# Other DRAM layouts for the gated rows, Y, the first result and the output of a two-layer convolution kernel

**Trace summary.** The page is one execution under the profiler, slowest core; times in us unless marked ns, Lnnn a source line. Parts: engine busy times, 40 slices in busy tenths (PEclk is TensorE's granted clock), DMA queues, the critical chain, the costliest instruction groups (busy, mean ns, idle before and its releaser), DMA issues.

```text
span 9995.8 us, 191789 instructions
## 1 busy us (share of the span) xinstructions
PE 8258.1 (83%) x68304; PEld 4608.4 (46%) x68304; DVE 5332.2 (53%) x7025; ACT 3765.6 (38%) x5412; POOL 3657.0 (37%) x2637
## 2 busy tenths in 40 slices
PE   1999999995587879788888879788888889788895
PEld 0444444442454545455454545454554545454441
DVE  2222222221476667566666667575666667575651
ACT  0110111110254445444444445444444545444440
POOL 2211222220244444444444444444444444444430
PEclk5999999997699999999999999899999999999995
DMA  9455555552257999999999999999999999999999
GB/s 84 68 101 101 96 87 88 88 94 51 51 145 183 239 230 250 230 240 236 237 236 233 240 231 247 232 239 229 238 242 230 239 234 246 233 239 232 235 287 226
DMA packets 1508589, 1916.01 MB, mean 192 GB/s; under 512 B 105408, under 2 KB 1155136, under 8 KB 1499392
## 3 DMA queue, kind: packets, MB, share of 16 engines
q1 hardware_dynamic: 1507712, 1904.62, 82.9%
HBM read 1130.35 MB, written 774.05 MB: 191 GB/s over the span
## 4 chain that ended last, share of the span: by engine, by line
issue 40%; POOL 24%; PE 5%; DMA 2%; DVE 2%; ACT 1%; SPq 1%; POOLq 0%; DVEq 0%; ACTq 0%
POOL gs L853 14%; POOL y L848 7%; POOL xn L842 3%; DMA yt<-Y 2%; PE dw L1164 2%; PE front L1123 1%; DVE cw L987 1%; SPq L757 1%; PE front L1133 1%; PE pd L1183 0%; DVE f L1016 0%; PE pd L1179 0%; DVE g L1038 0%; PE mid L1149 0%; DMA xin<-xs 0%
## 5 line engine op out<-in xcount | busy, mean ns | idle before, releaser
L1164 PE MATMUL dw<-ct,cw 128*128 128x363 f16 x18432 | 3292.1, 327 | 0.0
L853 POOL TENSOR_TENSOR gs<-g,gs 128x1090 f16<-128x1090 f32 x768 | 1822.9, 2374 | 2858.2 <-ACT gs L929 2858.2
L1164 PEld LDWEIGHTS dw<-ct,cw 128*128 128x128 f16 x18432 | 1704.9, 100 | 1384.2 <-issue 519.4
L554 PE MATMUL psC<-xn,c_Wc 128*128 (+1 forms) x9216 | 2042.0, 384 | 132.5 <-DVE img L493 88.9
L1038 DVE TENSOR_TENSOR g<-dw,g 128x363 f32<-128x363 f32 x2304 | 1200.6, 529 | 871.4 <-PE dw L1164 779.2
L923 ACT ACTIVATE g<-mid,c_w1g 128x363 f32<-128x363 f32 x2304 | 1175.2, 557 | 1171.5 <-PE mid L1149 1116.0
L848 POOL TENSOR_TENSOR y<-unfolded,y 128x512 f16<-128x512 f32 x768 | 1035.0, 1371 | 1252.6 <-ACT y L917 1252.6
L554 PEld LDWEIGHTS psC<-xn,c_Wc 128*128 128x128 f16 x9216 | 902.4, 98 | 1260.6 <-issue 132.5
L929 ACT ACTIVATE gs<-g 128x1090 f16<-128x1090 f32 x768 | 852.7, 1110 | 1352.0 <-DVE g L1038 1351.8
L987 DVE TENSOR_TENSOR cw<-c_tabs,c_cmask 128x1024 f16<-128x1024 f16 x768 | 1294.6, 1686 | 0.0
L1179 PE MATMUL pd<-yt,c_W 128*64 128x512 f16 x3072 | 530.8, 428 | 608.0 <-DMA yt<-Y 599.6
(11 more groups left out here) (98 smaller groups left out, 5576.5 us busy)
## 6 DMA issues: line engine op xcount, KB each, us to landing
Gd<-gs SPq DMA_DIRECT2D x768, 545.0 KB, 6.5
gt<-Gd SPq DMA_DIRECT2D x768, 545.0 KB, 9.2
ct<-Y SPq DMA_DIRECT2D x384, 562.0 KB, 9.3
Y<-y SPq DMA_DIRECT2D x192, 1056.0 KB, 16.8
yt<-Y SPq DMA_DIRECT2D x768, 264.0 KB, 9.1
img<-in_x SPq DMA_DIRECT2D x32, 2048.0 KB, 24.5
raw<-in_x SPq DMA_DIRECT2D x64, 1024.0 KB, 18.1
xs<-img SPq DMA_DIRECT2D x32, 2048.0 KB, 18.9
```

Of the source, the lines that this page charges most:

```text
L554: last = nc.tensor.matmul(psC[:, p, :], a["Wc"][:, wi, si * 4 + kw, :], view(xn[b][:], di * (RP + 2) * FR_W + (c * 4 + si) * FR_W + kw, [[ ...
L853: nc.gpsimd.tensor_tensor(gs[S % 3][:, 1], g[S % 2][:], gs[S % 3][:, 0], ALU.subtract).then_inc(glo, 1)
L1164: last = nc.tensor.matmul(dw[:, b, 0:NB], cw[S % 3][:, wi, q, :], view(ct[G % 3][:], s * Y1W + b * NB + (q // 2) * TP + q % 2, [[1, NB]]), ...
```

**Timings so far.**

| | us |
|---|---|
| three runs | 10016.69, 11151.87, 10013.4 |
| median of the three | 10016.69 |
| the profiled execution | 9997.92 |
| its span | 9995.8 |

**Computes.**

```
x = x + conv4x4(shifted(gn(x)), W(gates))      # layer 0, W from 33 small gates
x = gn(x);  h = conv1x1(x, w_in)               # layer 1, 64 -> 192 channels
h = irfft2(rfft2(h in 16x16 patches) * fft_w)
x1, x3, x5 = h*w1, depthwise3x3(h), depthwise5x5(h)
x = x_in + conv1x1([gelu(x1)*x3, gelu(x1)*x5, x1], w_out)
```

**Change tried.** Only the order of data in DRAM changes, with the access patterns and host tables that follow from it (the mask `cmask`, `sel`, the tables `tab`, `w1c`, `w3`, `wg`, `d_Bf`, and the host's reshape of the output). The work of PE, DVE, ACT and POOL is the same in number and shape.

- Gd is laid out in the order of `gt`: for each of 3 x 16 (third of channels, tile) the 128 rows of a `gt` load lie one after the other, GDR = 2*GW each.
- Y1 becomes [tile][channel group][16 rows of high and low parts]: the 128 rows of a `yt` load lie one after the other, and the 8 partitions of `ct` that come from one tile do.
- `y_store` becomes eight DMAs of 32 partitions (every other one) x 16 runs of 528 bytes, in place of two of 64 x 32.
- xs has the rows of a half channel sorted by row modulo 4, and its rows per partition are XP = 64*HW + 64 floats apart. `post` becomes eight DMAs of 64 x 16 rows in place of two of 64 x 64. `x_load` is one DMA of 128 x 4 runs of 2 KB, `residual_in` one DMA of 128 runs of 8 KB.
- The output has the same sorting, and `residual_out` is one DMA of 128 runs of 8 KB, all of it one contiguous megabyte. The host puts the output in order.

```diff
-Y1N = HID * 32 * Y1W
+Y1G = 16 * Y1W
+Y1P = NG * Y1G
+Y1N = 16 * Y1P
+GDR = 2 * GW
+XP = 64 * HW + 64
+XIM = P * XP
+def every_other(ap, off, dims, p0):
+    step = ap.ap[0][0]
+    return bass.AP(tensor=ap.tensor, offset=ap.offset + p0 * step + off, ap=[[2 * step, C // 2]] + [list(d) for d in dims])
...
 # post
-                    sp.dma_start(dram(xs, n * IM + par * HW, [[HW * HW, C], [2 * HW, RP], [1, HW]]),
-                                 view(img[b][:], 0, [[HW, RP], [1, HW]], C, C * par)).then_inc(img_out[b], 16)
+                    for h in range(2):
+                        for odd in range(2):
+                            sp.dma_start(dram(xs, n * XIM + h * C * XP + (2 * odd + par) * 16 * HW, [[XP, C], [HW, 16], [1, HW]]),
+                                         view(img[b][:], (32 * h + odd) * HW, [[2 * HW, 16], [1, HW]], C, C * par)).then_inc(img_out[b], 16)
...
 # x_load
-                for h in range(2):
-                    sp.dma_start(view(xin[:], 0, [[HW, 16], [1, HW]], C, C * h),
-                                 image_rows(a["xs"], n, h, 16 * qq, 16, 1)).then_inc(x_in, 16)
+                sp.dma_start(view(xin[:], 0, [[4 * HW, 4], [1, 4 * HW]]),
+                             dram(a["xs"], n * XIM + qq * 4 * HW, [[XP, P], [16 * HW, 4], [1, 4 * HW]])).then_inc(x_in, 16)
 # y_store
-                    sp.dma_start(dram(a["Y1"], (n % RING) * Y1N + k * C * Y1W + 1 + (16 * h + 8 * half + 1) * TP,
-                                      [[Y1W, C], [HID * Y1W, 32], [1, HALF // 2]]),
-                                 view(y[:], half * (HALF // 2), [[HALF, 32], [1, HALF // 2]], C, C * h)).then_inc(y_out[half], 16)
+                    for s in range(2):
+                        for part in range(2):
+                            sp.dma_start(dram(a["Y1"], (n % RING) * Y1N + k * 8 * Y1G + (2 * part + s) * Y1W + 1 + (16 * h + 8 * half + 1) * TP,
+                                              [[4 * Y1W, 32], [Y1P, 16], [1, HALF // 2]]),
+                                         every_other(y[:], part * HALF + half * (HALF // 2), [[2 * HALF, 16], [1, HALF // 2]],
+                                                     C * h + s)).then_inc(y_out[half], 16)
 # tiles
-                                                [[HID * Y1W, 32], [2 * Y1W, 4], [1, 2 * Y1W]])).then_inc(c_in[G % 3], 16)
+                                                [[Y1P, 16], [2 * Y1W, 8], [1, 2 * Y1W]])).then_inc(c_in[G % 3], 16)
 # gates_store
-                sp.dma_start(dram(a["Gd"], (n % RING) * GDN + (S // 2) * P * 4 * GW + (S % 2) * 2 * GW, [[4 * GW, P], [1, 2 * GW]]),
+                G = S // 2
+                sp.dma_start(dram(a["Gd"], (n % RING) * GDN + G // 8 * 16 * P * GDR + (G % 8 * 16 + S % 2) * GDR,
+                                  [[P * GDR, 16], [2 * GDR, 8], [1, GDR]]),
 # operands
-                sp.dma_start(gt[k][:], dram(a["Gd"], (n % RING) * GDN + k * P * 32 * GW + at * 32 * GW,
-                                            [[2 * GW, 16], [512 * GW, 8], [1, 2 * GW]])).then_inc(d_in[k], 16)
+                sp.dma_start(gt[k][:], dram(a["Gd"], (n % RING) * GDN + (k * 16 + at) * P * GDR,
+                                            [[8 * GDR, 16], [GDR, 8], [1, GDR]])).then_inc(d_in[k], 16)
-                                            [[Y1W, C], [HID * Y1W, 2], [1, 32 * TP]])).then_inc(d_in[k], 16)
+                                            [[8 * Y1W, 16], [Y1W, 8], [1, 32 * TP]])).then_inc(d_in[k], 16)
 # residual_in, residual_out
-                for h in range(2):
-                    sp.dma_start(view(res[i % 2][:], 0, [[HW, 16], [1, HW]], C, C * h),
-                                 image_rows(a["xs"], n, h, i, 16, 4)).then_inc(r_in, 16)
+                sp.dma_start(res[i % 2][:].rearrange("p a b -> p (a b)"),
+                             dram(a["xs"], n * XIM + i * 16 * HW, [[XP, P], [1, 16 * HW]])).then_inc(r_in, 16)
...
+                sp.dma_start(dram(a["out"], n * IM + i * P * 16 * HW, [[16 * HW, P], [1, 16 * HW]]),
+                             res[i % 2][:].rearrange("p a b -> p (a b)")).then_inc(r_out, 16)
...
```

More of the change, by code:

```diff
@@ L359, in prep @@
             def prep(n, b, m):
-                sp.wait_ge(img_out[b], OPEN + m * 32)
+                sp.wait_ge(img_out[b], OPEN + m * 128)
                 if not isinstance(n, int) or n:
@@ L382, in _ @@
             post(N - 1, 1)
-            sp.wait_ge(img_out[0], OPEN + 32 * (N // 2))
-            sp.wait_ge(img_out[1], OPEN + 32 * (N // 2))
+            sp.wait_ge(img_out[0], OPEN + 128 * (N // 2))
+            sp.wait_ge(img_out[1], OPEN + 128 * (N // 2))
         @block.gpsimd
@@ L654, in until @@
                 eng.wait_ge(s, value)
-        def image_rows(ap, n, h, row, rows, step):
-            return dram(ap, n * IM + (64 * h + row) * HW, [[HW * HW, C], [step * HW, rows], [1, HW]])
         def patch(part, s):
@@ L715, in _ @@
             sp.wait_ge(zpad, 3)
-            sp.sem_inc(r_out, OPEN * 64)
+            sp.sem_inc(r_out, OPEN * 32)
             def x_load(n, qq):
@@ L735, in tiles @@
                 for half in range(2):
-                    sp.wait_ge(y_out[half], (n * KC + G // 8 + 1) * 32)
+                    sp.wait_ge(y_out[half], (n * KC + G // 8 + 1) * 128)
                 sp.sem_inc(issued, 1)
-                sp.dma_start(ct[G % 3][:], dram(a["Y1"], (n % RING) * Y1N + G * 8 * Y1W,
-                                                [[HID * Y1W, 32], [2 * Y1W, 4], [1, 2 * Y1W]])).then_inc(c_in[G % 3], 16)
+                sp.dma_start(ct[G % 3][:], dram(a["Y1"], (n % RING) * Y1N + G * Y1G,
+                                                [[Y1P, 16], [2 * Y1W, 8], [1, 2 * Y1W]])).then_inc(c_in[G % 3], 16)
             def gates_store(n, S):
@@ L771, in residual_out @@
                 sp.sem_inc(issued, 1)
-                for h in range(2):
-                    sp.dma_start(image_rows(a["out"], n, h, i, 16, 4),
-                                 view(res[i % 2][:], 0, [[HW, 16], [1, HW]], C, C * h)).then_inc(r_out, 16)
+                sp.dma_start(dram(a["out"], n * IM + i * P * 16 * HW, [[16 * HW, P], [1, 16 * HW]]),
+                             res[i % 2][:].rearrange("p a b -> p (a b)")).then_inc(r_out, 16)
             def body(n, proj, after):
@@ L830, in _ @@
             residual_out(N - 1, 3)
-            sp.wait_ge(r_out, 32 * 4 * N + OPEN * 64)
+            sp.wait_ge(r_out, 16 * 4 * N + OPEN * 32)
         @block.gpsimd
@@ L882, in scale @@
                 act.wait_ge(co_set, n * 4 + qq + 1)
-                act.wait_ge(x_in, (n * 4 + qq + 1) * 32)
+                act.wait_ge(x_in, (n * 4 + qq + 1) * 16)
                 nc.scalar.activation(xin[:], xin[:], ACT.Identity, bias=co[:, 1:2], scale=co[:, 0:1]).then_inc(n32, 1)
@@ L914, in unfold_high @@
                 act.wait_ge(freed, slot_no(n, F, s) + 1)
-                until(act, y_out[s // 4], (n * KC + F - 1) * 32)
+                until(act, y_out[s // 4], (n * KC + F - 1) * 128)
                 for e in range(2):
@@ L1041, in project @@
                 dve.wait_ge(d_used[KC - 1], n * 16 + it + 1 + OPEN)
-                dve.wait_ge(r_in, (n * 4 + it // 4 + 1) * 32)
+                dve.wait_ge(r_in, (n * 4 + it // 4 + 1) * 16)
                 rows = view(res[it // 4 % 2][:], 2 * (it % 2) + it // 2 % 2, [[HW, 16], [4, 32]])
@@ L1242, in program @@
         a["ws"] = nc.dram_tensor("ws", (65536,), F32, kind="Internal").ap()
-        a["xs"] = nc.dram_tensor("xs", (N * C * HW * HW,), F32, kind="Internal").ap()
+        a["xs"] = nc.dram_tensor("xs", (N * XIM,), F32, kind="Internal").ap()
         a["Y1"] = nc.dram_tensor("Y1", (RING * Y1N,), F16, kind="Internal").ap()
@@ L1311, in _layouts @@
     d["d_id16"] = np.eye(P, dtype=np.float16)
-    d["d_cmask"] = (p[:, None] % 4 == np.arange(4)).astype(np.float16)
+    d["d_cmask"] = (p[:, None] // 2 % 4 == np.arange(4)).astype(np.float16)
     m = np.arange(32)
-    d["d_sel"] = ((p[:, None] % 4 == m % 4) & (p[:, None] % 32 // 8 == m // 8)).astype(np.float16)
+    d["d_sel"] = ((p[:, None] // 2 % 4 == m % 4) & (p[:, None] % 32 // 8 == m // 8)).astype(np.float16)
     order = _tile_order()
@@ L1325, in _layouts @@
     tab = np.stack([taps(L1_conv_w3, 3, 1), taps(L1_conv_w5, 5, 0)], -1)
-    tab = tab.reshape(NG, 4, 2, 16, 4, 32).transpose(3, 1, 0, 2, 4, 5).reshape(16, 1, 4, 2 * NG, 128)
-    d["tab"] = np.broadcast_to(tab, (16, 2, 4, 2 * NG, 128)).reshape(P, 2 * NG, 128)
+    tab = tab.reshape(NG, 4, 2, 16, 4, 32).transpose(3, 1, 0, 2, 4, 5).reshape(16, 4, 1, 2 * NG, 128)
+    d["tab"] = np.broadcast_to(tab, (16, 4, 2, 2 * NG, 128)).reshape(P, 2 * NG, 128)
     w1 = np.asarray(L1_conv_w1).reshape(HID)
-    d["w1c"] = w1.reshape(KC, C)[:, p // 2].T
+    d["w1c"] = w1.reshape(KC, C)[:, p // 4 * 2 + p % 2].T
     d["d_w1g"] = w1.reshape(NG, 4, 2)[:, p % 4].transpose(1, 0, 2).reshape(P, 2 * NG)
@@ L1334, in _layouts @@
     wx = d.pop("wout")[2 * HID * C:].reshape(KC, C, C).transpose(1, 0, 2)
-    d["w3"] = np.repeat(wx, 2, 0)
```

(8 more changed lines are left out.)

4 lines of the change are left out of this document (2 added, 2 removed).

**Effect.** New time over old: 0.9735, so faster.

The changed kernel takes 9757.4 us (median of four runs, 9741.9 to 9765.5) against 10016.7 before (median of three, 10013.4 to 10031.9): a ratio of 0.9735, 95% interval 0.9715 to 0.9755 (the quotient of these two medians, 0.974, lies in it). A fourth run of the kernel before, 11151.9 us, is left out of this: it is a slow execution, 11% above the others of the same kernel. The profiled execution's span is 9739.8 us, 256 less than the 9995.8 before.

A forecast was written before the change was run, and what follows sets the result against it. PE's own order of work plus 35 us of DMA per image bounds the loop, DMA the tail. Loop minus 179, last body 8, tail 52, first xin loads 4: minus 243 us, forecast 9760, range 9530 to 9990.

The forecast's parts named there:

- the head and middle stalls: PE's waits for operands at a loop body's head (18.7 us becomes 15.3) and in its middle (minus 2.4 us).
- the tail: After the steady loop, bound by DMA: 205 us becomes 153, minus 52 us.
- The place of the gain: Per image of the loop minus 12.8 us, mostly operand waits of PE behind Y stores; DMA share near 0.8.
- gt: Operand load whose packets come side by side; with yt, a projection step falls from 3.6 to 2.4 us.
- yt: Operand load beside gt, alternating between two places before; side by side it shares in minus 1.2 us per step.
- ct and the gates store: Load and store taken as unchanged; bounds minus 0.3 us for a ct, plus 1 us for a gates store.
- First result and output: Fewer, larger packets: residual loads and stores minus 2.2 us each; xin loads minus 1 us per image.
- Rival A: Packet order in DRAM does not matter, only size; gt and yt steps stay 3.6 us: 9930 us, chance 0.20.
- Y store at zero: Y store in eight DMAs stays at 14 us; bounds minus 2.2 to plus 7.6 us, taken as zero.
- The Trainium skill's rule: Advice against splitting the Y store: at 2.0 us per DMA, plus 12 us per store if nothing overlapped.
- Rival B: The Y store becomes dearer where PE stalls and takes back more than loads give: plus 320, 10310 us, chance 0.12.
- Rival C: DMA has so much room that PE never waits, in loop or tail: 9400 us, chance 0.10.

The follow-up runs named there:

- experiment 1: Changed kernel with the gated rows' layout put back (gates store, gt load, order of wg): 9855.4 us, ratio 0.983 to the kernel before.
- experiment 2: Changed kernel with Y's layout put back (Y store in two DMAs, ct, yt, host tables): 9706.7 us, ratio 0.968 to the kernel before.
- experiment 4: Kernel before with its Y store cut into eight DMAs, same addresses and packets: 10014.1 us, ratio 1.000.
- experiment 10: Changed kernel with the eight DMAs of each Y store issued one per unit slot: 9372.6 us, ratio 0.935 to the kernel before.
- experiment 12: Changed kernel with Y's layout as before and the Y store in eight DMAs issued one per unit slot: 9365.5 us, ratio 0.934.
- experiment 8: Changed kernel with the output alone put back to 512-byte runs, two DMAs each time: 9774.5 us, ratio 0.975 to the kernel before.
- experiment 7: Changed kernel with rows of the first result 32,768 bytes apart, without the 64 extra floats: 9764.2 us.

**Why the prediction came out, and which of its steps did not.**

The forecast was 9760 us and the measured time is 9757, minus 2.65% where minus 2.6% was forecast. Where the time is lost (the head and middle stalls behind Y stores, and the tail) was rightly read. That the number came within 3 us is luck, as two steps of the sum missed in opposite directions. Of its 243 us it gives 56 to the first result and the output, which measured 224. The other 187 it gives to cheaper operand loads at the head, in the middle, behind the other Y stores and in the tail; the gated rows and Y together measured 98 - 51 = 47.

- *The place of the gain*: right in the main. Per image minus 11.5 us (12.8 forecast), but made up otherwise: PE's waits for operands fell by 7.9 where 11.8 were forecast, its waits for ACT by 4.0 where the prediction has 1 for xin (and says that no edit touches the short waits in the front), and its busy time by 1.5 where nothing was forecast. The tail from the first residual load at 9586.7 to 9735 us 148 us (153 forecast), the head stall 12.5 to 14.8 (15.3 forecast), the middle one 7.8 (7.0), waits for operands 25.4 us per image (20 to 24). All else, the first and last bodies above all, gave some 30 us (256 of the span, less 161 of the 14 bodies, less 64 from the last gates store to the end) where 12 were forecast. The DMA share of an image fell to 0.89, and not to near 0.8.
- *gt*: the direction and its bound were right. The shortest landing fell by 1.2 us, not the 0.8 that I read off ct. The layout is worth 98 us. The 348 GB/s that gave the bound of 2.4 us for a step is misread: by the trace the window of the earlier trace rows is not free of operands, as 72 of its packets have the 2112 bytes of yt. The number came out all the same: over 9640 to 9680 us, in its tail, the changed kernel moves 338 GB/s, which is 2.5 us for the bytes of a step.
- *yt*: wrong in its cause. I gave its alternating order a share of the 1.2 us per step. It is slow beside the old gt and quick beside the new one, whatever its own order (experiments 1 and 2).
- *ct and the gates store*: the step that said nothing would change failed. The gates store went to its upper bound (plus 1.1 us, where the bound was 1), and ct plus 1.1 us, beyond the bounds of minus 0.3 to 0 that I gave it. The reason given, that both keep their step inside a DMA engine, rests on which partitions one DMA engine serves, and no trace here shows that. Y's layout costs 51 us.
- *First result and output*: the term that was mis-sized most. The sum has 45 us in the loop (2.2 and 1 per image), 7 in the tail (33 us become 26) and 4 at the start, 56 in all; it measured 224. (Rival A puts the tail's part at 18, with eight transfers at 2.2 us; the sum has seven that take 4.7 us each before, where the step itself prices one at 5.9.) The xin transfer itself was priced about right: it takes 5.3 us before and 3.9 after (the lines are below), and the prediction has 4.7, then 3 to 4.7. What it is worth to the engines was not. I took the xin load at 1 us per image because what PE lost behind it was called small, without pricing the 17.6 us that ACT waits in the earlier trace rows. PE's waits for the gelu fell by 4.0 us per image. And I counted the residual load at the head only, while residual loads and xin loads each stand in the queue four times per image. Which of the two omissions was the larger is not shown.
- *Y store at zero*: right. Experiment 4 has the number of pieces at nothing, and a store takes 15.3 us in place of 15.8 (experiment 2).
- *The Trainium skill's rule* (DMA: Bandwidth & Descriptors, Rules for kernel authors) of at least 1 MiB per DMA does not decide here by experiment 4. The 2.0 us per DMA that the prediction took from that page is a fit to DMAs issued from GpSimd, while these are issued from SP, and experiment 4 finds none of it. The rule's other half, one 128-partition transfer rather than two over disjoint halves, goes with where the gain was: an xin load is one DMA of 128 partitions now and takes 3.9 us, where the two DMAs of 64 took 5.3, although its packets shrank from 8 KB to 2 KB. The DMA view over the first xin load, 2409.7 to 2415 us of the kernel before and 2410.8 to 2414.7 us of the changed one:

```profile
DMA packets 160, 1.05 MB, mean 198 GB/s; under 512 B 32, under 2 KB 32, under 8 KB 32
```

```profile
DMA packets 523, 1.04 MB, mean 267 GB/s; under 512 B 14, under 2 KB 14, under 8 KB 523
```

Rival A fell: order in DRAM matters, for gt by 98 us to the good, and for ct to the bad. Rival B fell: the store did not become dearer, though another transfer of Y did. Rival C, all stalls gone, was no part of this change; experiments 10 and 12 reach it by the order of issue, and its 9400 us was near what they measured.

**What to carry to other kernels.**

A queue that is served in order is read at its waits: find the longest transfer in front of what the bound engine waits for, and spread it over the slots before making anything cheaper. That was worth 411 us alone, the new layouts 264. When several layouts are changed at once, undo them one at a time: here one of three was a loss, hidden in the sum. A load's price is not only the wait of the bound engine; a wait of ACT for it can come back in what ACT does later, as PE's waits for the gelu did here.

**What the runs showed of the hardware that I had not expected.**

- A slow load slows the one that is issued beside it: yt's shortest landing is 4.5 or 4.6 us with the old gt and 3.6 or 3.7 with the new, whatever its own layout.
- A load that reads its runs eight by eight side by side (ct, shortest landing 5.0 us) can be dearer than one that reads them four by four (3.9 us), and a padded step doesn't cure it (4.9 us).
- An xin load of 1.05 MB in two DMAs of 64 partitions goes at 198 GB/s with 8 KB packets, one of 128 partitions at 267 GB/s with 2 KB packets. The size of the packets is not what holds the first back: 8 KB packets from the same tensor `xs` take 0.595 us each in the old xin load, and 0.366 us each in the new residual load, one DMA of 128 partitions (its packets alone, in experiment 8's trace). The 64 extra floats are not the cause of the second (experiment 7 leaves the time as it was). The halves and the old distance of 65,536 bytes between channels were not tried apart.
- Six more DMAs per store, 36 per image, cost nothing that can be measured when the queue is full anyway.
